# A graph network on one core: six destination slots a tile in place of eight, and a rearranged prologue

**Trace summary.** One profiled execution on the slowest core, in us unless ns is written; L12 is line 12 of the kernel. 1 busy time (PEld: TensorE's weight loads), 2 busy tenths in 40 slices (PEclk: granted clock), 3 DMA queues, 4 the chain that ended last, 5 costly groups with the idle time before them and its releaser, 6 DMA issues.

```text
span 16272.0 us, 464600 instructions
## 1 busy us (share of the span) xinstructions
PE 15318.3 (94%) x161382; PEld 13511.9 (83%) x161382; DVE 9146.9 (56%) x24121; ACT 3749.8 (23%) x8730; POOL 11840.9 (73%) x12538
## 2 busy tenths in 40 slices
PE   5999999999999999999999998999999989999998
PEld 4777777777888888888888888988888877777777
DVE  4444444445655556555565655555565655555555
ACT  2333333333111111111111111111111111111111
POOL 4767776766777777767777776777777767777777
PEclk9999999999999999999999999999999999999999
DMA  2222222222333333333333333333333321111111
GB/s 73 68 69 68 70 68 68 69 68 78 86 86 86 86 86 86 86 90 86 86 86 86 87 86 89 87 86 86 87 86 86 86 50 21 21 21 21 21 21 26
DMA packets 1305408, 1141.11 MB, mean 70 GB/s; under 512 B 536016, under 2 KB 879529, under 8 KB 1304989
## 3 DMA queue, kind: packets, MB, share of 16 engines
q1 hardware_dynamic: 903106, 1036.38, 23.2%
q0 software_dynamic: 400768, 103.40, 8.0%
q10 hardware_dynamic: 1472, 0.47, 0.0%
HBM read 905.90 MB, written 233.11 MB: 70 GB/s over the span
## 4 chain that ended last, share of the span: by engine, by line
PE 35%; POOL 30%; issue 16%; DMA 11%; DVE 6%; another core or an unknown queue 1%; ACT 1%; DVEq 0%; SPq 0%; POOLq 0%; ACTq 0%
POOL xj L643 30%; PE pm L979 11%; DMA xj<-table,idxh 10%; PE pz L1056 9%; PE ph L957 4%; PE ph L1056 4%; PE ph L950 3%; DVE xb L1388 2%; PE phalf L967 2%; DMA idxh<-in_src_h 1%; DVE pick L1439 1%; PE phalf L994 1%; DVE z L1370 1%; PE phalf L1001 1%
## 5 line engine op out<-in xcount | busy, mean ns | idle before, releaser
L643 POOL DMA_INDIRECT xj<-table,idxh x12524 | 11838.4, 945 | 4400.1 <-issue 3961.8
L774 ACT COPY mom<-pm 128x512 f32<-128x512 f32 (+1 forms) x4040 | 2354.4, 583 | 10380.4 <-PE pm L979 10131.6
L1056 PE MATMUL pz<-pieces,pick 128*128 128x224 bf16 x42420 | 4433.4, 260 | 0.0
L1056 PEld LDWEIGHTS pz<-pieces,pick 128*128 128x128 bf16 x42420 | 4016.0, 99 | 426.6 <-issue 410.7
L979 PE MATMUL pm<-xb,h2e 128*128 128x128 f32 x25856 | 3642.0, 284 | 475.1 <-DVE xb L1388 463.6
L979 PEld LDWEIGHTS pm<-xb,h2e 128*128 128x128 f32 x25856 | 3144.9, 192 | 961.4 <-DVE xb L1388 800.4
L1056 PE MATMUL ph<-pieces,pick 128*128 128x224 bf16 x33936 | 3561.3, 261 | 75.7 <-DVE pieces L1433 75.7
L1388 DVE TENSOR_TENSOR xb<-xj,phot 128x512 f32<-128x512 f32 x4040 | 2741.9, 679 | 1311.5 <-DMA xj<-table,idxh 1287.8
L1056 PEld LDWEIGHTS ph<-pieces,pick 128*128 128x128 bf16 x33936 | 3242.0, 100 | 199.5 <-issue 178.6
L1387 DVE COPY hot<-phot 128x32 f32<-128x32 f32 x3232 | 617.5, 191 | 3667.3 <-DMA xj<-table,idxh 3546.5
L1439 DVE TENSOR_SCALAR pick<-code,jbase 128x512 bf16<-128x512 f16 x6377 | 1991.2, 381 | 2.2 <-DMA code<-code_d 2.2
(11 more groups left out here) (121 smaller groups left out, 6362.0 us busy)
## 6 DMA issues: line engine op xcount, KB each, us to landing
h2e<-h_d SPq DMA_DIRECT2D x2428, 256.0 KB
h_d<-h2e SPq DMA_DIRECT2D x812, 256.0 KB, 2.1
xj<-table,idxh POOLq DMA_INDIRECT x12524
code<-code_d SPq DMA_DIRECT2D x912, 128.0 KB
idxh<-in_src_h SPq DMA_DIRECT2D x1012, 8.0 KB
sums_d<-sums SPq DMA_DIRECT2D x1010, 6.4 KB
at6h<-in_attr6h SPq DMA_DIRECT2D x816, 12.0 KB
at8h<-in_attr8h SPq DMA_DIRECT2D x204, 64.0 KB
```

The lines of the kernel that those rows point to most:

```text
L643: pool.indirect_dma_start(xj[:, u, k, 0:F], None, table[:, :], bass.IndirectOffsetOnAxis(ap=idxh[:, u // HQ, u % HQ * QT + k:u % HQ * QT + ...
L774: nc.scalar.copy(mom[0:rowsn, u // HQ, u % HQ * QT:(u % HQ + 1) * QT, :, :].rearrange("p t i s -> p (t i s)"), pm[u % 2][0:rowsn, :]).then ...
L1056: last = nc.tensor.matmul(pzk[k][t // 2][:, t % 2 * ZW:(t % 2 + 1) * ZW], pick[:, k, j, t * P:(t + 1) * P], pieces[:, j, c, :], start=j == ...
```

**Old kernel.**

| | before |
|---|---|
| median of 3 runs | 16275.22 us |
| the profiled execution's own time, and its span | 16273.8 us, 16272.0 us |
| busy: TensorE / its weight loads | 15318.3 us (94%) / 13511.9 us (83%) |
| busy: VectorE / ScalarE / GpSimd | 9146.9 us (56%) / 3749.8 us (23%) / 11840.9 us (73%) |
| granted TensorE clock, mean | 0.99 |
| chain that ended last, by engine | PE 35%, POOL 30%, issue 16%, DMA 11%, DVE 6% |

**Reference program.**

```python
h = relu(layernorm(x))
w = (gelu(gelu(attr6 @ kW1 + kb1) @ kW2 + kb2) @ kW3 + kb3).reshape(-1, 16, 16)
for i in range(4):
    msg = einsum('ei,eio->eo', h[src], w)
    h = gelu(segment_sum(msg, dst) * inv_deg + h @ root_W[i] + root_b[i])
x = x + h
h = relu(layernorm(x))
msg = einsum('ea,aoi,ei->eo', attr8, weight_matrix, h[src])
out = x + relu(segment_sum(msg, dst) + bias)
```

**Change tried.** S goes from 8 to 6, so every tile's buffers, products and copies are a quarter narrower, and a tile whose highest node is 6 or more above its lowest takes the program to the general path. In the prologue, the tables of 101 rows are loaded (and the codes stored) as 96 and 5 rows; x is loaded first on ScalarE's queue; VectorE normalizes before it works on the tables, and computes the codes before the highest nodes and the fit; SyncE stores the zeros and the node table before it waits for the bases; GpSimd's queue loads the root weights. Some partition ranges are cut to the 96 slots of a half.

```diff
-S = 8
+S = 6
 NIT = -(-E // (U * QE))
+NB = NIT // 16 * 16
...
-        pslot = phalf[:, SLOTS:SLOTS + R]
+        pslot = phalf[0:SLOTS, SLOTS:SLOTS + R]
...
-            sp.dma_start(prep_i[:, :], dst_i).then_inc(s_edge, 16)
-            sp.dma_start(prep_dt[:, :], dst_t).then_inc(s_edge, 16)
-            sp.dma_start(xs[:, :, :], x_p).then_inc(s_x, 16)
-            sp.dma_start(prep_si[:, :], src_r).then_inc(s_edge, 16)
-            sp.dma_start(prep_ci[:, :], src_c).then_inc(s_edge, 16)
+            for rows_of in (slice(0, NB), slice(NB, NIT)):
+                sp.dma_start(prep_i[rows_of, :], dst_i[rows_of, :]).then_inc(s_edge, 16)
+            for rows_of in (slice(0, NB), slice(NB, NIT)):
+                sp.dma_start(prep_si[rows_of, :], src_r[rows_of, :]).then_inc(s_edge, 16)
+            sp.dma_start(prep_dt[:, :], dst_t).then_inc(s_cols, 16)
+            sp.dma_start(prep_ci[:, :], src_c).then_inc(s_cols, 16)
+
+            sp.wait_ge(s_zsrc, 1)
+            for m in range(B):
+                sp.dma_start(sums_rows(0, m, NROW), zero[:, :]).then_inc(s_put[m], 16)
+            for seg in range(NS):
+                sp.wait_ge(s_nodes, seg + 1)
+                sp.dma_start(table_p[:, columns(seg), :], nodes[:, columns(seg), :]).then_inc(s_tab, 16)
...
-            sp.dma_start(code_d[0:NIT, :], prep_sc[:, :]).then_inc(s_cstored, 16)
+            for rows_of in (slice(0, NB), slice(NB, NIT)):
+                sp.dma_start(code_d[rows_of, :], prep_sc[rows_of, :]).then_inc(s_cstored, 16)
...
-                store_table(0)
...
+            pool.wait_ge(s_clear, 1)
+            for c in range(JC):
+                pool.dma_start(root_all[c * F:(c + 1) * F, :, c * F:(c + 1) * F],
+                               root_W.rearrange("d i o -> i d o")).then_inc(s_mixw, 16)
+                pool.dma_start(root_all[JB:JB + 1, :, c * F:(c + 1) * F],
+                               root_b.rearrange("(a d) f -> a d f", a=1)).then_inc(s_mixw, 16)
...
+            act.dma_start(xs[:, :, :], x_p).then_inc(s_x, 16)
...
-                                   pm[u % 2][0:rowsn, :]).then_inc(s_mev, 1)
+                                   pm[u % 2][0:rowsn, 0:QT * F * S]).then_inc(s_mev, 1)
...
+            dve.memset(zero[:, :], 0.0).then_inc(s_zsrc, 1)
+            dve.memset(nodeT[:, :, :], 1.0)
+
+            dve.wait_ge(s_x, 16)
+            norm(1)
...
             dve.wait_ge(s_edge, 64)
...
+            link(nc.vector.tensor_copy(prep_sf[:, 0, :], prep_si[:, :]))
+            split(prep_sf[:, 0, :], prep_sf[:, 1, :], prep_sf[:, 2, :], J)
+            split(prep_sf[:, 2, :], prep_sf[:, 3, :], prep_sf[:, 4, :], BG)
...
+            dve.wait_ge(s_cols, 32)
             link(nc.vector.tensor_copy(prep_df[:, :], prep_dt[:, :]))
```

More of the change, by code:

```diff
@@ L269, in gnn_program @@
         s_edge = sem("edge_places_loaded")
+        s_cols = sem("edge_columns_loaded")
         s_base = sem("tile_bases_ready")
@@ L340, in gnn_program @@
         s_genc = sem("general_constants_made")
-        s_gclear = sem("general_buffers_cleared")
         s_idx = [sem(f"idx_loaded{u}") for u in range(U)]
@@ L395, in _ @@
             sp.wait_ge(s_codes, 1)
-            sp.dma_start(code_d[0:NIT, :], prep_sc[:, :]).then_inc(s_cstored, 16)
+            for rows_of in (slice(0, NB), slice(NB, NIT)):
+                sp.dma_start(code_d[rows_of, :], prep_sc[rows_of, :]).then_inc(s_cstored, 16)
             sp.dma_start(code_d[NIT:NIT + 2, :], prep_sc[0:2, :]).then_inc(s_cstored, 16)
[L398 to L402, removed]
+            sp.wait_ge(s_cstored, 48)
             def zeros(layer):
@@ L657, in general @@
             def general():
-                pool.memset(mix[:, :], 0.0).then_inc(s_gclear, 1)
-                pool.memset(below[:, :], 1.0).then_inc(s_gclear, 1)
-                pool.wait_ge(s_gclear, 2)
+                pool.memset(mix[:, :], 0.0).then_inc(s_genc, 1)
+                pool.memset(below[:, :], 1.0).then_inc(s_genc, 1)
+                pool.wait_ge(s_genc, 2)
                 pool.affine_select(out=below[:, :], in_=below[:, :], compare_op=ALU.is_ge, fill=0.0,
@@ L689, in layer_gathers @@
                 def layer_gathers(layer):
-                    pool.wait_ge(s_tab, DEPTH * NS * 16 + 16 if layer is LAST else (layer + 1) * (NS * 16))
+                    pool.wait_ge(s_tab, (DEPTH + 1) * NS * 16 + 16 if layer is LAST else (layer + 2) * (NS * 16))
                     pool.nop(nofuse=True)
@@ L727, in _ @@
             act.dma_start(outb[:, :], bias.rearrange("(a f) -> a f", a=1).to_broadcast([P, F])).then_inc(s_wt, 16)
[L728 to L734, removed]
             def deviation(count):
@@ L747, in _ @@
             deviation(1)
+            act.wait_ge(s_wt, 16 * 11)
             def fast():
@@ L851, in general @@
             def general():
-                act.wait_ge(s_gclear, 1)
+                act.wait_ge(s_genc, 1)
                 for c in range(JC):
@@ L924, in _ @@
             pe.wait_ge(s_const, 6)
-            pe.wait_ge(s_mixw, 16 * 2 * JC)
             pe.wait_ge(s_relt, 1)
             for h in range(LH):
-                nc.tensor.matmul(pz[0][:, h * NIT:(h + 1) * NIT],
+                nc.tensor.matmul(pz[0][0:SLOTS, h * NIT:(h + 1) * NIT],
                                  prep_r[:, h, :, :].rearrange("p t s -> p (t s)"), ident[0:NIT, 0:NIT],
@@ L1124, in general @@
                 pe.wait_ge(s_genw, 16 * (JC + 3))
-                pe.wait_ge(s_genc, 2)
+                pe.wait_ge(s_genc, 4)
                 def h1_product(n, u, rnd):
@@ L1242, in _ @@
             dve.memset(prep_bad[:, :], 0.0)
+            dve.memset(zero[:, :], 0.0).then_inc(s_zsrc, 1)
+            dve.memset(nodeT[:, :, :], 1.0)
+            dve.wait_ge(s_x, 16)
+            norm(1)
+            for seg in range(NS):
+                nc.vector.tensor_scalar(nodes[:, columns(seg), :], nodes[:, columns(seg), :], 0.0, None,
+                                        ALU.max).then_inc(s_nodes, 1)
             dve.wait_ge(s_edge, 64)
@@ L1248, in _, with split @@
                                     axis=AX.X, op=ALU.min).then_inc(s_base, 1)
-            dve.memset(zero[:, :], 0.0).then_inc(s_zsrc, 1)
-            dve.memset(nodeT[:, :, :], 1.0)
+            def split(n, a, b, div):
+                link(nc.vector.tensor_scalar(a, n, 1.0 / div, 0.5 / div - 0.5, ALU.mult, ALU.add))
+                link(nc.vector.tensor_scalar(a, a, MAGIC, None, ALU.add))
+                link(nc.vector.tensor_scalar(a, a, MAGIC, None, ALU.subtract))
+                link(nc.vector.tensor_scalar(b, a, float(-div), None, ALU.mult))
+                link(nc.vector.tensor_tensor(b, b, n, ALU.add))
+            link(nc.vector.tensor_copy(prep_sf[:, 0, :], prep_si[:, :]))
+            split(prep_sf[:, 0, :], prep_sf[:, 1, :], prep_sf[:, 2, :], J)
+            split(prep_sf[:, 2, :], prep_sf[:, 3, :], prep_sf[:, 4, :], BG)
+            link(nc.vector.tensor_scalar(prep_sf[:, 5, :], prep_sf[:, 3, :], float(P), None, ALU.mult))
+            nc.vector.tensor_tensor(prep_sc[:, :], prep_sf[:, 5, :], prep_sf[:, 1, :], ALU.add).then_inc(s_codes, 1)
             link(nc.vector.tensor_reduce(prep_t[:, 1, :], prep_f[:, :, :], axis=AX.X, op=ALU.max))
+            dve.wait_ge(s_cols, 32)
             link(nc.vector.tensor_copy(prep_df[:, :], prep_dt[:, :]))
[L1254 to L1258, removed]
             dve.wait_ge(s_const, 6)
@@ L1276, in _ @@
             dve.wait_ge(s_bfull, 16 * (2 + B))
-            nc.vector.tensor_tensor(rel[:, :], prep_df[:, :], rel[:, :], ALU.subtract)
-            nc.vector.tensor_copy(base_i[0:1, :], prep_hb[0:1, :])
             link(nc.vector.tensor_tensor(prep_h[:, 3, :], prep_h[:, 1, :], prep_h[:, 3, :], ALU.is_ge))
@@ L1284, in _ @@
             nc.vector.tensor_reduce(prep_bad[0:NIT, 0:1], prep_h[:, 7, :], axis=AX.X, op=ALU.add).then_inc(s_fit, 1)
+            nc.vector.tensor_tensor(rel[:, :], prep_df[:, :], rel[:, :], ALU.subtract)
+            nc.vector.tensor_copy(base_i[0:1, :], prep_hb[0:1, :])
             link(nc.vector.tensor_tensor(sel[:, :], ident[:, 0:R], ident[:, O32:O32 + R], ALU.add))
@@ L1288, in _ @@
                 link(nc.vector.tensor_tensor(sel[:, :], sel[:, :], ident[:, j * O32:j * O32 + R], ALU.add))
[L1289 to L1306, removed]
             link(nc.vector.tensor_copy(prep_cf[:, 0, :], prep_ci[:, :]))
@@ L1310, in _ @@
             link(nc.vector.tensor_copy(bcode[:, :], prep_cf[:, 4, :]))
+            dve.wait_ge(s_fitsum, 1)
+            link(nc.vector.tensor_copy(relS[0:SLOTS, :].rearrange("p (n h) -> p h n", h=LH),
+                                       pz[0][0:SLOTS, 0:NH].rearrange("p (h n) -> p h n", h=LH)))
             nc.vector.tensor_scalar(flag[:, :], pz[1][:, 0:1], 1.0, None, ALU.min).then_inc(s_flag, 1)
@@ L1401, in half @@
                     dve.wait_ge(s_win, gh + 1)
-                    nc.vector.tensor_tensor(place[:, m, :], iotap,
```

(9 more changed lines are left out.)

**Effect.** Run time stayed within half a per cent, up by 0.23%.

The changed kernel takes 16312.29 us (median of 15 runs, 16306.43 to 16316.48) against 16276.36 us before (15 runs): a ratio of 1.0023, 95% interval 1.0015 to 1.003. It is slower by about 0.2%, and 207 us over the 16,105 us forecast.

What follows compares the result with a forecast made beforehand. GpSimd's gathers were taken to bound four of five layers, with GpSimd waiting for TensorE's moments in the first. Prologue 80 us plus first layer 100 us made 180, of which 170 was kept: 16,105 us, range 16,000 to 16,185.

Steps and rivals of the forecast that it cites:

- GpSimd's gathers bind the last four layers: Middle and last layers: gathers stand back to back, 1.25 us each, so six slots give almost nothing in four of five layers.
- The prologue gives 80 us: Prologue: tables of 101 rows become 96 and 5, code store leaves the path; gathers start near 85 instead of 165 us.
- The first layer gives 100 us: First layer, GpSimd waiting for TensorE's moments: products of 96 columns for 128 give 80 us, half messages some 20 us.
- The way that was named for a slower kernel: General path: one tile's 128 sorted edges touching seven nodes sends all there, over 60,000 us; chance of slower 0.15.

**Why the prediction was wrong.**

The main cause: with six slots TensorE's granted clock in the first layer falls again and again from 1.00 (2.4 GHz) to 0.50 (1.2 GHz), mostly for 10.2 us in every second iteration. An iteration takes 41.66 us with a fall and 36.89 us without, where the kernel before took 37.67 us at 1.00. The gathers of that layer, which wait for TensorE, take 3,933.7 us in place of 3,795.4: 138 us lost, more than the 94.5 us that the new prologue gained. Six slots with the old prologue took 16402.12 us, eight slots with the new one 16178.41 us, both 16312.29 us and neither 16276.36 us.

That it is the clock, and not the products themselves, was shown by adding work. With one product of the identity with itself in each of four quads of every first-layer iteration, which nobody reads, the kernel took 16123.53 us and the clock was 1.00. With the moment products padded back to 128 columns it took 16167.38 us at 0.98. The place matters: an iteration is eight quads of four tiles, those four are the half without one-hot products, and the same useless products in the other half made it 16509.7 us at 0.92, which is not explained. Spreading the one-hot products over quads 0, 2, 4 and 5 left the clock at 0.94 (16283.35 us). What in the six slots brings the clock down is less certain. The stretch holds a short wait of TensorE for ScalarE's gelu, 0.35 us with eight slots and 0.55 us with six, and the useless products in it filled that wait too. Splitting the wait in two of 0.3 us left the clock at 0.93; eight slots with a wait of 0.47 us kept it at 1.00; and the padded moments brought it to 0.98 with a wait of 0.50 us. So the narrower products are the better supported reason, but a wait of 0.55 us with eight slots was not tried, and how much of either it takes stays open. The stretch was not free of falls before the change: with eight slots the clock fell there four times between 400 and 3900 us, for 3.4 us each.

Point by point:

- GpSimd's gathers bind the last four layers, so these give almost nothing: right. In the same 2,700 us of the middle layers 2,134 gathers ran where 2,133 had, and from the second layer on the kernel gained 8.0 us.
- The prologue gives 80 us, because the edge tables arrive sooner in 96 and 5 rows: right, a little small. The first gather starts at 70.76 us in place of 165.29, 94.5 us earlier. The tables of 101 rows had loaded at 24 to 30 GB/s; with 96 and 5 rows all loads together run mostly at 200 to 400. How much of the gain is the new order of the steps was not measured by itself. The Trainium skill (DMA: Bandwidth & Descriptors, "Why a DMA increments its semaphore by 16 and not by 1") says that a transfer is spread over the largest number of DMA engines, up to 16, that divides the slowest dimension of both of its access patterns; by that 101 rows go to one engine and 96 to 16. The trace agrees with it by these rates; which engines worked was not read.
- The first layer gives 100 us, because TensorE binds it and each quad's products get shorter: this step failed. In place of 100 us gained, 138 us were lost. Its size was nearly right at full clock: 37.67 less 36.89 us is 0.78 us an iteration, 79 us in 101. What failed was to price the thinner work at the old clock. Before the change TensorE was busy for 2764.47 of 2,800 us in that layer at 1.00, and the forecast took it for given that less work leaves that clock as it is.
- The forecast's sum without the falls can be estimated: 101 iterations of 36.89 us are 3,726 us, 208 us less than the 3,933.7 measured; 16306.8 less 208 is 16,099 us, next to the 16,105 us forecast. The kernel with useless work that held the clock agrees: it took 16123.53 us, and less its 0.23 us more an iteration (37.12 for 36.89) that is about 16,100. The missing term was the clock. That the rest comes so close is partly luck: the prologue gave 14 us more than forecast and the first layer would have given about 21 less.
- The way that was named for a slower kernel, a tile that spans seven nodes and sends all to the general path, did not happen: the trace shows the fast path's gathers, 12,524 as before.

The Trainium skill (TensorE: Matmul & The Clock Gate, "What's actually happening") tells of two states, 1.2 and 2.4 GHz, and says that "the default state is throttled, and activity releases the throttle". The trace agrees with the two levels. The same page of the Trainium skill, in "HAM oscillation — how this bites in real kernels", tells of falls behind waits for DMA; here no wait of TensorE in the first layer from 400 to 3200 us was longer than 0.6 us and the records show it busy for 2760.39 of 2,800 us, and the clock fell all the same.

**What to carry to other kernels.**

Where TensorE binds a stage and its granted clock is 1.00, that clock is a term of the sum: a change that makes products narrower has to be priced at both levels, and the granted clock of the stage is the first number to look at afterwards. If it has fallen, work that nobody needs, put into the stretch where it falls, can be worth far more than it costs (here 189 us for four small products an iteration), and the same work in the other half of the iteration cost 197 us. The row count of a table is worth a look beside its size: with 96 and 5 rows in place of 101, and in the new order, the loads that had kept VectorE waiting 92.76 us were done at 30 us.

**What was not expected of the hardware.**

The clock halved while the records showed no TensorE wait over 0.6 us; six slots in place of eight, which make moments and half messages 96 columns wide in place of 128, were enough with the old prologue too (0.94). The fall came in most second iterations and lasted 10.2 us; with the moments back at 128 columns it lasted 3.4 us, and with useless work in the other half of the iteration 13.7 us, which stays unexplained. In the middle layers a clock of 0.98 in place of 0.99 cost nothing, as the gathers bind there.
